# Attention ends with sums spread by a 0/1 matmul, second attention by single columns, in a two-layer block on eight cores

## The edit

At an attention's end the two transposes, the copy between them and the division by a broadcast reciprocal go. One matmul with a 0/1 matrix (`sel`) spreads each head's sum of weights over the rows of its values; the reciprocal is taken of the spread sums, multiplied into the copied result, and that is projected by an output matrix laid out in the same row order (`wos`), in two matmuls, one for each pair of columns. A unit of the second attention is now one column of heads of all 256 queries for two row groups. The second layer's keys and values follow the first output projection in another order. In the opening the constant rows are stacked first, the values of the first layer move behind the first scores, and one copy moves from ScalarE to VectorE. Before the experts x3h is copied first, the logits are computed behind the first expert's hidden matmuls, and the last quarter of w2l is computed in four pieces among the experts. The counts in WARM change. Cut to its core:

```diff
-WARM = {'load': 22, 'ctx': 3, 'main_k': 3, 'lnx': 3, 'main_q': 4, 'spread': 3, 'first': 5, 'evac': 3, 'divide': 4, 'on': 2,
-        'stats': 8, 'root': 4, 'fp6': 6, 'xd': 2, 'x2': 4, 'turned': 3}
+WARM = {'load': 14, 'ctx': 9, 'main_k': 2, 'lo': 2, 'sums': 2, 'divide': 2, 'add': 3, 'hi': 3, 'stats': 9, 'root': 5, 'fp6': 7, 'xd': 3,
+        'x2': 4, 'turned': 3, 'main_q': 4, 'lo_q': 2, 'evac': 3}
...
-         1: [(half, rg, ts) for half in (1, 0) for ts in ((0, 1), (2, 3)) for rg in (LEFT, RIGHT)]}
...
+         1: [(None, rg, (t,)) for t in range(NT) for rg in (LEFT, RIGHT)]}
...
+WIDTH = {(0, 1): 64 + 128, (0, 0): 128, (1, None): 2 * S}
...
                 part = slice(k * E * FB * 64, (k + 1) * E * FB * 64)
                 sp.dma_start(w1raw[:, part], w1[:, part]).then_inc(s[f"w1_in{k}"], 16)
+                if k == 0:
+                    sp.dma_start(wkv[1][:], kv1).then_inc(s["kv1_in"], 16)
+                    sp.dma_start(wqo[1][:], qo1[:, 0:512]).then_inc(s["qo1_in"], 16)
+            sp.wait_ge(s["wos_blank"], 2)
+            for l, src in enumerate((qo0, qo1)):
+                for i in range(4):
+                    sp.dma_start(wos[l][32 * i:32 * i + 16], src[:, 512:].rearrange("(t i r) n -> i r t n", t=2, i=4)[i]).then_inc(s[f"wos_in{l}"], 16)
...
-                if m == len(ts) - 1 and not causal:
+                if m == many - 1 and not causal:
...
-
-                    keep_warm("first", bank(kbank(0), 0, S), start=False)
+                if (l, n) == (0, 0):
+
+                    values(0)
                 subtract(l, n)
...
-            def turn_weighed(l, q):
-
-                pe.wait_ge(s["pvs_sb"], 2 * l + 2 - q)
-                for tp in range(2):
-                    last = pe.transpose(bank(WBANK[l][q], S + tp * 128, 128), pvs[:, q, tp * 128:tp * 128 + 128], ident)
-                last.then_inc(s["pvT_ps"], 1)
-
-            def turn_on(l, q):
-
-                pe.wait_ge(s["on_sb"], 2 * l + 2 - q)
-                pe.transpose(TURN[l][q], on[:, q], ident).then_inc(s["onT_ps"], 1)
-
-            def project_on(l, q):
-
-                pe.matmul(Y[q], ones[:], lrow("bo", 128 * l, 128), start=True, stop=False, skip_group_check=True)
-                pe.wait_ge(s["onT_sb"], 2 * l + 2 - q)
-                pe.matmul(Y[q], half(onT, q), wqo[l][:, NT * 128:], start=False, stop=True, skip_group_check=True).then_inc(s["y_ps"], 1)
+            def weigh_column(t):
+
+                for kt in range(2):
+                    for i in range(4):
+                        o_p = weights_at(1, None, i, t) + kt * S
+                        last = pe.matmul(BK[32 * i:32 * i + 32, 0, t // 2 * S:t // 2 * S + S], vst[1][:, kt, NT * i + t], P[:, o_p:o_p + S],
+                                         start=t % 2 == 0 and kt == 0, stop=t % 2 == 1 and kt == 1, skip_group_check=True)
+                return last
+
+            def sums(l, k, n):
+
+                pe.wait_ge(s["pvs_sb"], n)
+                pe.matmul(SUMS[l][k], sel[:], pvs[:, k], start=True, stop=True).then_inc(s["sums_ps"], 1)
+
+            def project_bias(l, q):
+
+                pe.matmul(Y[l][q], ones[:], lrow("bo", 128 * l, 128), start=True, stop=False, skip_group_check=True)
+
+            def project_on(l, q, tp):
+
+                src = on[:, q, tp * 128:tp * 128 + 128] if l == 0 else on[:, tp, q * 128:q * 128 + 128]
+                last = pe.matmul(Y[l][q], src, wos[l][:, tp], start=False, stop=tp == 1, skip_group_check=True)
+                if tp == 1:
+                    last.then_inc(s["y_ps"], 1)
 
             def turn_normed(name, dst):
                 for qt in range(2):
                     pe.wait_ge(s["normed_sb"], 2 * LN.index(name) + qt + 1)
                     last = pe.transpose(half(dst, qt), xn[name][:, qt], ident)
                 last.then_inc(s["normedT_ps"], 1)
-
-            def first_columns(l):
...
             turn(TURNED, lambda qt: cin[:, qt]).then_inc(s["ctxT_ps"], 1)
+            pe.wait_ge(s["rows_sb"], 1)
+            stack_rows("k", 0, range(NT))
+            stack_rows("q", 0, range(NT))
+            keep_warm("ctx", bank(5))
+            pe.wait_ge(s["ctxT_sb"], 1)
+            turn_normed("lnx", bank(7, S))
...
+            pe.wait_ge(s["normedT_sb"], 1)
+            pe.wait_ge(s["bnat_sb"], 1)
             keep_warm("main_k", bank(5))
-            pe.wait_ge(s["normedT_sb"], 1)
             project("q", 0, TURNED, xnT[0])
-            pe.wait_ge(s["rows_in"], 16)
-            stack_rows("k", 0, range(NT))
-            stack_rows("q", 0, (0, 1))
+            keep_warm("lo", bank(5))
             pe.wait_ge(s["spread_set"], 6)
             pe.wait_ge(s["lo_k"], 1)
             spread_high("k", range(NT))
             spread_low("k", 0, range(NT))
-            stack_rows("q", 0, (2, 3))
-            keep_warm("lnx", bank(5))
             pe.wait_ge(s["lo_q"], 1)
-            spread_high("q", range(NT))
-            spread_low("q", 0, range(NT))
-            pe.wait_ge(s["kv0_in"], 16)
-            pe.wait_ge(s["late_row_in"], 16)
-            pe.wait_ge(s["ones_set"], 2)
-            values(0)
-            pe.wait_ge(s["rounded"], 4)
-            first_columns(0)
+            for ts in ((0, 1), (2, 3)):
+                spread_high("q", ts)
+                spread_low("q", 0, ts)
+            pe.wait_ge(s["rounded"], 5)
...
-            pe.wait_ge(s["exp_sb"], 10)
-            for tp in range(2):
-                weigh(0, 0, tp, LEFT)
+            weigh(1, 0)
+            for q in range(2):
+                project_bias(0, q)
             pe.wait_ge(s["exp_sb"], 12)
             for tp in range(2):
-                last = weigh(0, 0, tp, RIGHT)
+                last = weigh(0, tp)
             last.then_inc(s["weighed_ps"], 1)
-            turn_weighed(0, 1)
-            keep_warm("evac", bank(3))
-            turn_weighed(0, 0)
-            turn_on(0, 1)
+            weigh(1, 1).then_inc(s["weighed_ps"], 1)
+            pe.wait_ge(s["sel_set"], 2)
+            sums(0, 0, 1)
+            keep_warm("sums", bank(3))
+            sums(0, 1, 2)
             keep_warm("divide", bank(3))
-            pe.wait_ge(s["qo0_in"], 16)
-            turn_on(0, 0)
-            project_on(0, 1)
-            keep_warm("on", bank(3))
-            project_on(0, 0)
+            pe.wait_ge(s["wos_in0"], 64)
+            for n, q in enumerate((0, 1)):
+                pe.wait_ge(s["on_sb"], n + 1)
+                for tp in range(2):
+                    project_on(0, q, tp)
...
+            values(1)
             project("k", 1, KMAIN[1], ctxT)
-            values(1)
-            pe.matmul(bank(2, 128), ones[:], lrow("gamma", 0, 2 * D), start=True, stop=True)
+            keep_warm("add", bank(3))
             pe.wait_ge(s["wdq_sb"], 1)
-            pe.transpose(bank(2, 0, 128), wdq[:], ident).then_inc(s["wdT_ps"], 1)
+            pe.transpose(bank(6, 0, 128), wdq[:], ident)
+            pe.matmul(bank(6, S), ones[:], lrow("gamma", 0, 2 * D), start=True, stop=True).then_inc(s["wdT_ps"], 1)
+            keep_warm("hi", bank(3))
+            pe.wait_ge(s["hi_k"], 2)
+            pe.matmul(KMAIN[1], neg_eye, hi["k"][:], start=False, stop=True, skip_group_check=True).then_inc(s["left_k1"], 1)
...
             stack_rows("k", 1, range(NT))
-            keep_warm("spread", MAIN)
-            pe.wait_ge(s["hi_k"], 2)
-            pe.matmul(KMAIN[1], neg_eye, hi["k"][:], start=False, stop=True, skip_group_check=True).then_inc(s["left_k1"], 1)
             pe.wait_ge(s["x1_sb"], 2)
-            for qt in range(2):
-                pe.matmul(FFN[qt], ones[:], lrow("ffn_b"), start=True, stop=False, skip_group_check=True)
             keep_warm("stats", MAIN)
             pe.wait_ge(s["lo_k"], 2)
             spread_high("k", range(NT))
...
+            spread_high("q", (0, 1))
+            keep_warm("lo_q", bank(5))
             pe.wait_ge(s["lo_q"], 2)
-            spread_high("q", range(NT))
-            spread_low("q", 1, range(NT))
-            keep_warm("spread", bank(2))
-            first_columns(1)
+            spread_low("q", 1, (0, 1))
+            spread_high("q", (2, 3))
+            spread_low("q", 1, (2, 3))
...
+            scores(1, 1)
+            scores(1, 2)
             pe.wait_ge(s["exp_sb"], 16)
-            weigh(1, 1, 0).then_inc(s["weighed_first_ps"], 1)
+            weigh_column(0).then_inc(s["weighed_first_ps"], 1)
+            scores(1, 3)
+            scores(1, 4)
+            pe.wait_ge(s["exp_sb"], 20)
+            weigh_column(1).then_inc(s["weighed_ps"], 1)
             scores(1, 5)
-            pe.wait_ge(s["exp_sb"], 20)
-            weigh(1, 1, 1).then_inc(s["weighed_ps"], 1)
             scores(1, 6)
-            turn_weighed(1, 1)
+            pe.wait_ge(s["pvs_sb"], 3)
+            pe.wait_ge(s["exp_sb"], 24)
+            weigh_column(2)
             scores(1, 7)
-            pe.wait_ge(s["exp_sb"], 24)
-            weigh(1, 0, 0)
-            turn_on(1, 1)
```

(200 more changed lines are left out.)

115 lines of the change are left out of this document (53 added, 62 removed).

## The computation

```python
x = x + tanh(g_xattn[0]) * attn0(layernorm(x), ctx)      # mask: image blocks, causal text
x = x + tanh(g_ffn[0]) * ffn0(layernorm(x))              # xd @ wd.T + bias, both fp6 (e2m3) with a scale for each 32
x = x + tanh(g_xattn[1]) * attn1(layernorm(x), ctx, side_bias, key_padding_mask)
x = x + tanh(g_ffn[1]) * moe(layernorm(x))
# attn: softmax(q k^T * scale + mask) v, then @ Wo + bo
# moe:  top 2 of 8 experts, relu(t @ W1.T + b1) @ W2.T + b2, weighted; layernorm(t + sum)
```

## The kernel as it stood

| what | value |
|---|---|
| three runs | 119.23, 119.25, 117.26 us |
| the profiled execution's own time | 116.76 us |
| its span, slowest core | 114.9 us (eight cores: 113.5 to 115.0) |
| granted clock of the eight cores | 0.953 to 0.967 |
| PE / DVE / ACT / POOL busy | 101.9 / 69.3 / 54.6 / 43.1 us |
| chain that ended last | PE 58%, POOL 11%, issue 10%, DVE 7%, DMA 5%, ACT 5% |

### Profiler output for the unedited kernel

How to read it: one execution, slowest core, us unless ns; L and a number is a source line. 1 busy time by engine, 2 the same in 40 slices (tenths; PEclk the granted TensorE clock), 3 DMA queues, 4 the chain that set the end, 5 groups by cost and what they waited for, 6 DMA issues and landing times.

```text
span 114.9 us, 2460 instructions; the slowest of 8 cores (113.5 to 115.0 us)
## 1 busy us (share of the span) xinstructions
PE 101.9 (89%) x963; PEld 88.7 (77%) x963; DVE 69.3 (60%) x189; ACT 54.6 (48%) x122; POOL 43.1 (37%) x64
## 2 busy tenths in 40 slices
PE   5968999999999999997999999755996999999840
PEld 5956888899777999776888888534996999999630
DVE  6623348995459700423996622475589978768772
ACT  4044337953211454933398571002684678666100
POOL 5999952951021100110299980093000142222120
PEclk9999999999998559999999999999589999999999
DMA  2999899700000000000000000000000000000001
GB/s 68 185 307 342 262 306 352 291 11 0 3 6 0 3 0 0 0 3 0 6 0 0 6 0 6 0 0 0 0 0 0 0 6 0 3 0 0 0 0 46
DMA packets 2673, 6.35 MB, mean 55 GB/s; under 512 B 720, under 2 KB 1745, under 8 KB 2278
## 3 DMA queue, kind: packets, MB, share of 16 engines
q1 hardware_dynamic: 2310, 5.87, 16.5%
q10 hardware_dynamic: 288, 0.25, 1.1%
q0 software_dynamic: 64, 0.08, 0.3%
HBM read 6.07 MB, written 0.13 MB: 54 GB/s over the span
## 4 chain that ended last, share of the span: by engine, by line
PE 58%; POOL 11%; issue 10%; DVE 7%; DMA 5%; ACT 5%; ACTq 1%; POOLq 1%; DVEq 0%
PE BK L260 11%; POOL w2l L1059 6%; DMA cst<-in_cst 5%; POOL w1l L1059 4%; PE BK L359 4%; PE BK L442 3%; PE BK L436 3%; PE BK L439 3%; PE BK L342 3%; PE BK L460 3%; DVE xn_lnf L812 3%; PE BK L388 2%; PE BK L288 2%; PE BK L461 2%; PE BK L462 2%
## 5 line engine op out<-in xcount | busy, mean ns | idle before, releaser
L260 PE MATMUL BK<-zeros 128*128 128x256 f32 x135 | 26.0, 336 | 2.0 <-DVE zeros L960 1.2
L260 PEld LDWEIGHTS BK<-zeros 128*128 128x128 f32 x135 | 21.5, 229 | 3.4 <-DVE zeros L960 1.2
L832 DVE TENSOR_REDUCE mxs<-BK 128x2 fp32r<-128x512 f32 (+1 forms) x28 | 17.6, 685 | 4.9 <-PE BK L317 2.6
L690 ACT ACTIVATE P<-BK 128x512 f32<-128x512 f32 (+1 forms) x28 | 14.2, 570 | 7.2 <-PE BK L359 7.2
L711 ACT ACTIVATE P<-BK,late 128x256 f32<-128x256 f32 x32 | 12.8, 474 | 6.0 <-PE BK L442 5.8
L1059 POOL TENSOR_TENSOR w1l<-w1raw,w1h 128x1024 fp32r<-128x1024 f32 x4 | 9.4, 2377 | 9.1 <-ACT P L690 7.5
L947 DVE TENSOR_TENSOR stacks_sb<-P,stacks_sb 128x512 fp32r<-128x512 f32 x16 | 11.1, 693 | 0.7
L359 PE MATMUL BK<-neg,mxs 128*128 128x256 f32 (+2 forms) x64 | 11.3, 299 | 0.0
L460 PE MATMUL BK<-stacks_sb,w2h 128*128 128x256 f32 x32 | 9.5, 298 | 0.4 <-DVE stacks_sb L947 0.4
L436 PE MATMUL BK<-x3h,w1h 128*128 128x256 f32 x32 | 9.9, 308 | 0.0
L442 PE MATMUL BK<-x3l,w1h 128*128 128x256 f32 x32 | 9.8, 307 | 0.0
(11 more groups left out here) (206 smaller groups left out, 197.4 us busy)
## 6 DMA issues: line engine op xcount, KB each, us to landing
w1raw<-in_w SPq DMA_DIRECT2D x2, 1024.0 KB, 8.6
w2raw<-in_w SPq DMA_DIRECT2D x1, 2048.0 KB, 15.8
wkv<-in_kv SPq DMA_DIRECT2D x1, 320.0 KB, 11.1
wqo<-in_qo SPq DMA_DIRECT2D x1, 320.0 KB, 11.4
wkv<-in_kv SPq DMA_DIRECT2D x1, 256.0 KB, 5.7
wqo<-in_qo SPq DMA_DIRECT2D x1, 256.0 KB, 6.0
cin<-in_ctx ACTq DMA_DIRECT2D x1, 128.0 KB, 3.1
xin<-in_x SPq DMA_DIRECT2D x1, 128.0 KB, 2.9
```

Of the source, the lines that this page charges most:

```text
L260: pe.matmul(dst, zeros[:, 0:128], zeros[:], start=start, stop=True, skip_group_check=True)
L690: act.activation(P[:, at:at + len(ts) * w], bank(kbank(2 * n + j), 0, len(ts) * w), ACT.Exp, scale=SCALE).then_inc(s["exp_sb"], 1)
L832: dve.tensor_reduce(mxs[l][:, q, at:at + len(ts)], BK[:, QBANKS[l][n][j]].rearrange("p (h k) -> p h k", k=keys), AX, ALU.max).then_inc(s[" ...
```

## A guess before measuring

Matmuls, column copies and the vector work between them were taken to alternate from load to experts, so stages add up: 119.2 - 2.5 - 0.8 - 1.5 - 0.5 - 2.3 + 1.0 = 112.6 us, range 108.8 to 116.6.

## Measured

The kernel now needs 10.3% more time.

| | before | after |
|---|---|---|
| median | 119.0 us (117.26 to 119.25) | 130.35 us (129.63 to 130.5) |
| profiled execution, its slowest core's span | 116.76, 114.9 us | 130.23, 128.4 us |
| spans of the eight cores | 113.5 to 115.0 us | 120.6 to 128.4 us |
| granted clock of the eight cores | 0.953 to 0.967 | 0.884 to 0.928 |

The ratio is 1.1025, interval 1.0835 to 1.1215: slower, where 112.6 us was forecast. In some executions of most kernels single cores or a die ran longer and at a lower clock than in the others; the ratios leave these out, the medians are of all.

What follows compares the result with a forecast made beforehand.

Steps and rivals of the forecast that it cites:

- The attention ends: Transpose and copy give way to one wider matmul and wider reciprocal: 0.8 us less at the first end, 1.5 at the second.
- Between the layers: TensorE busy throughout at granted clock 0.70; more warming matmuls lengthen its queue, a steadier clock shortens it: 0.5 us less.
- The opening: Path to first scores: constant-row matmuls and first-layer values moved, query weights' copy off ScalarE, GpSimd's root earlier: about 2.5 us less.
- The third norm: Before the experts, GpSimd's subtraction, read as holding up the second normalising pass, moves into the experts: 2.3 us less.
- The late logits: Router logits come after the first expert's hidden matmuls, so the exponential ahead of the relus waits: 1 us more.
- The way to the other side: Late logits, more warming matmuls and a clock falling between layers and in experts eat the gains: 121.8 us; slower by over 2%: 0.04.

## Looking back

### Why the prediction was wrong

The main cause of the 11 us is the division by spread sums. Before, the result was transposed first, so that VectorE took the reciprocal of 16 sums a partition, in 0.25 us; after the change the sums stand in rows, and it takes the reciprocal of 256 elements a partition, 1.756 us each time, four times. With a copy (0.42 us) in each one's place the kernel took 116.71 us in its fastest execution, median 120.35; the kernel before beside it took 117.3 to 117.7 us in its three fastest, median 119.15. With four such reciprocals put into the kernel before, and nothing else, it rose from 119.2 to 129.07 us.

The loss has two parts. The length: with the reciprocals in place and TensorE kept busy on zeros meanwhile, the two attentions took 2.7 and 2.6 us longer than with copies, 5.3 us together. The clock: while VectorE divides, TensorE idles, and the stretches behind run at 1.2 GHz. With the idle time filled the ratio to the kernel before fell from 1.1025 to 1.0275: the fastest executions went from 129.63 to 120.41 us, the median from 130.35 to 125.61. From the first scores to the end, which leaves the opening out, the eight cores took 98.3 to 100.4 us before and 106.5 to 111.0 after the change, 101.8 to 103.3 with the idle time filled and 96.4 to 98.0 with copies. On the slowest core the slow clock thus costs more (7.7 us down to the filled 103.3) than the length. The metric takes the slowest core, so a fall of the clock that is long on a few cores counts in full: after the change the cores span 120.6 to 128.4 us, before it 113.5 to 115.0.

Point by point:

- **The attention ends, 2.3 us less forecast: this step failed.** It priced "one wider matmul and a wider reciprocal" as less than the transpose (0.33 us) and the copy (0.28 us) that go, and gave the reciprocal no price of its own. The matmul took 0.69 us for both its passes; the reciprocal took 1.76 us, four times a copy of its tile (0.42 us), and TensorE waited for it. In place of 2.3 us less the first attention took 20.2 to 20.7 us, against 17.1 to 17.7, and the second 22.4 to 24.9, against 19.6. Even with copies they took 17.5 and 19.7 us, so the new form gains nothing. The price could be had from the trace before: its reciprocals took 0.177 us at 4 elements a partition and 0.251 at 16, so 6.2 ns for each further element, and by that 1.73 us at 256 (an estimate). The page "VectorE: DVE Perf Modes" of the Trainium skill, section "First, the fixed hardware budget", says that reciprocal is an iterative divide with a repeat count of eight. The trace fits that in kind, as it is dear for each element: in one kernel 16 took 0.19 us and 256 took 1.75 us, 6.5 ns for each further one.
- **Between the layers, 0.5 us less by a steadier clock: wrong, as the clock fell for longer.** It weighed warming matmuls against the clock without asking what TensorE would do just ahead. On the slowest core it was busy 3.65 of the 5 us from 35 to 40 us and then ran at least ten microseconds at half clock; the stretch from the first projection to the transposes of the quantised input took 12.8 to 16.8 us, against 11.6 to 13.1. With copies it took 10.7 to 12.3, some 0.9 us less than before: without the reciprocals the clock was steadier, and this term would have held. The page "TensorE: Matmul & The Clock Gate" of the Trainium skill, section "Why this matters for your kernels", warns of long idle gaps between bursts of matmuls, as they bring the slow clock back. The filled and unfilled kernels here agree in kind, though TensorE's gaps at the attentions' ends were of 1.35 to 2.08 us only.
- **The opening, 2.5 us less: wrong on most cores.** First scores came at 12.7 to 17.4 us, against 14.5 to 15.7. On six cores, the latest among them, the matmuls that stack the constant rows ran at half pace (eight in 2.07 us, against 1.21 on the two others), though the granted clock of the slowest core reads 1.00 there. With 22 warming matmuls at the start instead of 14 the first scores came at 13.3 to 14.6 us; the total of that kernel was too scattered (124.58 to 134.5 us) to say what it is worth.
- **The third norm, 2.3 us less: right in kind, smaller in size.** The two normalising passes of VectorE went from 3.04 to 1.01 us once GpSimd's long subtraction no longer stood beside the second, and the stretch fell from 5.4 us to between 3.5 and 4.4, 3.7 with copies: 1.0 to 1.9 us less. Part of the price moved into VectorE's work in the experts (0.849 us a subtraction on the slowest core, from 0.693), but the time from the router's weights to the end stayed at 27.7 us (27.8 to 27.9 before).
- **The late logits, 1.0 us more: right in kind.** The stretch from the third norm to the router's weights took 9.1 us, against 8.0 to 8.6.
- **The way to the other side** had named a clock that falls again, at 121.8 us and with little chance. It came true in part, but through the reciprocal, which it did not name.

What the rest of the change is worth shows with copies: about 2 us less behind the first scores, most of which the late openings of some cores take back (116.71 us against 117.29 in the fastest executions).

Three things stay open. One is why some cores ran at half clock for nearly a whole first attention, as with 22 warming matmuls at the start. Another is how much of the slowest core's time hangs on the cold opening. The third is which waits the clock forgives: in the experts the slowest core was busy only 2.71 of the 5 us from 95 to 100 us, with two waits of 1.52 us, and its granted clock stayed at 1.00 to 105 us.

### What to carry to other kernels

Count a dear vector operation by its elements in a partition. With the queries on the partitions the reciprocal had 16 elements, with the sums in rows it has 256; so a layout that saves two transposes can cost more than they do. Taking the reciprocal first and spreading it with the 0/1 matmul afterwards would be no way out here, as a row of sums is 256 elements long before it is spread as well (no run tried it). Before a price is put on "the same operation, wider", find rows of the same operation at two widths: the trace before had 4 and 16, and they give nearly the measured length at 256. And where a vector step grows in front of a matmul, count TensorE's idle time twice: once as a wait, and once as the slow clock that may follow it, on the slowest core.

### What the runs showed of the hardware

The reciprocal of 128x256 took 1.74 to 1.76 us, whether it read PSUM or SBUF; that of 128x16 took 0.19 to 0.26 us and that of 128x4 0.18 us. And filling TensorE's waits with matmuls on zeros took the fastest execution from 129.63 to 120.41 us, and the median from 130.35 to 125.61 us, in a kernel whose useful work did not change.
